# A Fourier-domain 3x3 mixing as 32-row products in four row groups

### What is the reference?

```python
# layer 0: routed 3x3 convolution of the group-normalised input
x = x + _L0_conv_ref(_gn(x), w_experts, bias, fc_w, fc_b)
# layer 1: 3x3 convolution of the two-dimensional spectrum
x = x + _L1_conv_ref(_gn(x), w_real, w_imag, b_real, b_imag)

def _L1_conv_ref(x, w_real, w_imag, b_real, b_imag):
    X = jnp.fft.rfftn(x, axes=(-2, -1))
    Xr, Xi = jnp.real(X), jnp.imag(X)
    wr, wi = (jnp.transpose(jnp.flip(w, axis=(-2, -1)), (1, 0, 2, 3)) for w in (w_real, w_imag))
    Yr = _rconv(Xr, wr) - _rconv(Xi, wi) + b_real[:, None, None]
    Yi = _rconv(Xr, wi) + _rconv(Xi, wr) + b_imag[:, None, None]
    return jnp.fft.irfftn(lax.complex(Yr, Yi), axes=(-2, -1))
```

### What was edited?

The strip's partitions are now ordered row by channel instead of channel by row behind the layer-0 convolution (by reordered convolution weights, constants and the output's addresses). The mixing weights then are block-diagonal with blocks of 32 partitions (2 rows x 16 channels), and each block is multiplied by itself: 32 rows of the array, the fields stationary, 64 columns of weights moving (both results side by side), four such products in four row groups to four PSUM banks. That makes 144 products per strip. ScalarE evicts both results, transposed, in one copy (1024 elements per partition), and single-precision products bring them back: four with the identity, four with the Hilbert matrix. They run one strip later, after the next strip's small products. Weights per strip shrink from 768 to 192 f32 words in the building, and the loads of them from 416 KB to 128 KB with four buffers instead of two. The 64 edge matrices (2 MB) are held in SBUF at the start and copied by GpSimd.

```diff
-        wring = sb("wring", [P, 2, 7, P])
+        wring = sb("wring", [P, UN, WJ])
+        whalf = wring[:].bitcast(F16)
+        wmix = whalf[:, :, 0:NW].rearrange("k v (t h n) -> k v t h n", t=3, h=2)
+        tcols = sb("tcols", [P, 2, 8, P])
...
-        cps = [ps(f"cps{i}") for i in range(4)]
+        tps = ctx.enter_context(nc.psum_tensor("tps", [P, 4 * W], F32))
+        cps = [tps[:, W * i:W * (i + 1)] for i in range(4)]
+        ybank = (pbf, pj)
...
# TensorE
+                def columns(k, u, count):
+                    v = u % 2
+                    pe.wait_ge(s["x_ready"], k + 2)
+                    pe.wait_ge(w_loaded[u], count)
+                    pe.wait_ge(s["t_copied"], k + 1)
+                    for sg in range(2):
+                        for p in range(2):
+                            for t in range(3):
+                                for n, (hs, hmv) in enumerate(PAIRS):
+                                    for q in range(4):
+                                        rows = slice(32 * q, 32 * q + 32)
+                                        o = W * q + 4 * C * (2 * sg + p)
+                                        last = nc.tensor.matmul(tps[:, o:o + 4 * C], x16[rows, v, t, hs, sg, p],
+                                                                wmix[rows, u, t, hmv], start=(t, n) == (0, 0),
+                                                                stop=(t, n) == (2, 2))
+                    last.then_inc(s["t_done"], 1)
+
+                def rows_back(k, u):
+                    v = u % 2
+                    yb = ybank[v]
+                    pe.wait_ge(s["t_copied"], k + 2)
+                    pe.wait_ge(s["yp_ready"], k + 1)
+                    for m in range(4):
+                        nc.tensor.matmul(yb[:, m * P:(m + 1) * P], tcols[:, v, 2 * m], idm[:], start=m == 0, stop=False)
+                    for sg in range(2):
+                        for p in range(2):
+                            o = (2 * sg + 1 - p) * P
+                            nc.tensor.matmul(yb[:, o:o + P], tcols[:, v, 2 * (2 * sg + p) + 1], hm[:, sg, p],
+                                             start=False, stop=False)
+                    pe.wait_ge(s["f_ready"], b + 2)
+                    nc.tensor.matmul(yb[:], wedge[:, u], f16[:].rearrange("k a b c -> k (a b c)"), start=False,
+                                     stop=True).then_inc(s["y_done"], 1)
+
                 def mix_turn(it):
                     for u in range(UN):
                         k = b * NS + it * UN + u
...
+                        columns(k, u, (b * IT + it + 1) * 16)
+                        if not (isinstance(it, int) and it == 0 and u == 0):
+                            rows_back(k - 1, (u - 1) % UN)
-                turns(pe, mix_turn)
+                turns(pe, mix_turn, peel_first=True)
+                rows_back(b * NS + NS - 1, UN - 1)
...
# ScalarE, in each turn of the mixing
-                        act.wait_ge(s["beta_done"], k + 1)
-                        nc.scalar.activation(bfull[:, v].rearrange("k a b c -> k (a b c)"), cps[v][:],
-                                             ACT.Copy).then_inc(s["bt_ready"], 1)
+                        act.wait_ge(s["t_done"], k + 3)
+                        act.wait_ge(s["y_done"], k + 3)
+                        nc.scalar.activation(tcols[:, v].rearrange("k m (q n) -> k q m n", q=4),
+                                             tps[:].rearrange("k (q m n) -> k q m n", q=4, n=2 * C)[:, :, 0:8],
+                                             ACT.Copy).then_inc(s["t_copied"], 1)
...
# VectorE, in each turn of the mixing: the unfolding comes one strip later
-                        if not (first and u == 0):
-                            unfold(k - 1, i - 1, 1 - v, (b * (NS // 2) + it * 2 + (u - 1) // 2 + 1) * 16)
+                        if not (first and u < 2):
+                            unfold(k - 2, i - 2, v, (b * (NS // 2) + it * 2 + (u - 2) // 2 + 1) * 16)
...
# VectorE, at the end of each image
+                    unfold(n * NS - NS - 2, NS - 2, 0, (n * (NS // 2) - NS // 2) * 16)
                     unfold(n * NS - NS - 1, NS - 1, 1, (n * (NS // 2) - NS // 2) * 16)
```

More of the change, by code:

```diff
@@ L44 @@
 EPS = 1e-5
-WJ = 6 * P + P // 2
+NW = 3 * 2 * 4 * C
+WJ = (NW + P) // 2
 SX = 64.0
@@ L81, in emit @@
         halo_loaded = [sem(f"halo_loaded{i}") for i in range(2)]
-        w_loaded = [sem(f"w_loaded{i}") for i in range(2)]
+        w_loaded = [sem(f"w_loaded{i}") for i in range(UN)]
         w_stored = [sem(f"w_stored{i}") for i in range(2)]
@@ L97, in emit @@
         g1m = sb("g1m", [P, P])
+        g1x = sb("g1x", [P, P])
+        g1n = sb("g1n", [P, P])
         ghm = sb("ghm", [P, 96])
@@ L147, in emit, with spare @@
         zt = xparts[:, 1].rearrange("k a b -> k (a b)")
[L148 to L154, removed]
+        def spare(slot, slots, words):
+            return x1[:, slot:slot + slots].rearrange("k a b c d -> k (a b c d)")[:, 0:words]
+        bases = spare(0, 2, 18 * 2 * C).rearrange("k (u t n) -> k u t n", u=3, t=6)
+        dpack = spare(2, 2, 18 * 2 * C).rearrange("k (r a e n) -> k r a e n", r=2, a=3, e=3)
+        dall = spare(5, 5, 18 * P).rearrange("k (r a e n) -> k r a e n", r=2, a=3, e=3)
+        wf = spare(10, 1, 24 * C).rearrange("k (v t n) -> k v t n", v=2, t=6)
+        grows = spare(18, 1, P)
+        emall = spare(20, 8, NS * P // 2).bitcast(F16).rearrange("k (j n) -> k j n", n=P)
+        emraw = spare(28, 3, NX * 3 * P).rearrange("k (x n) -> k x n", x=NX)
+        ehraw = spare(31, 1, NX * P)[0:96].rearrange("k (x n) -> k x n", x=NX)
         bdiag, brow = x1[0:32, 14, 0, 0], x1[0:32, 15]
+        border = x1[0:32, 17, 0, 0]
         def col(i, n=P):
@@ L173, in emit @@
         pj = ps("pj")
+        ybank = (pbf, pj)
         scratch = nc.dram_tensor("wj_scratch", [NS, P, WJ], F32, kind="Internal").ap()
         x5 = x.rearrange("b c (j d) n -> b j c d n", d=D)
-        o5 = out.rearrange("b c (j d) n -> b j c d n", d=D)
+        o5 = out.rearrange("b c (j d) n -> b j d c n", d=D)
         const_dmas = [
[L180 to L183, removed]
+            (emraw, e_main), (fcwt[:], fcw), (fcbt[:], fcb),
+            (dall, d_all.rearrange("(c d) r a e n -> d c (r a e n)", d=D)), (emall, em.rearrange("j k n -> k j n")),
+            (grows, gavg.rearrange("(c d) n -> d c n", d=D)),
+            (gfr[:], gf_raw), (fsel[:], fselt), (bdiag, brow_w), (brow, frow), (tr[:], trig), (hm[:], hmat), (h16[:], hmat16), (mod[:], modt.rearrange("(c d) t j -> d c (t j)", d=D)), (g1m[:], gavg),
+            (ghalo_raw, ghalo), (idm[:], ident), (selm[:], sel.rearrange("(c d) t n -> d c (t n)", d=D)), (sgm, sgn)]
         for t in range(3):
-            const_dmas.append((ehalo[2 * C * t:2 * C * (t + 1)],
+            const_dmas.append((ehraw[2 * C * t:2 * C * (t + 1)],
                                e_halo[2 * C * t:2 * C * (t + 1)].rearrange("(r c) x n -> c r x n", r=2)))
-        CONSTS = 16 * len(const_dmas)
+        CONSTS = 16 * (len(const_dmas) + 1)
         def turns(eng, body, peel_first=False, peel_last=False):
@@ L281, in mix_turn @@
                         sp.wait_ge(s["y_done"], b * NS + i + 1)
-                        sp.dma_start(wflat[:, u % 2, 0:WJ], scratch[i]).then_inc(w_loaded[u % 2], 16)
-                        if not (isinstance(it, int) and it == 0 and u < 3):
-                            store(b, i - 3, (u + 1) % 2)
+                        sp.dma_start(wring[:, u], scratch[i]).then_inc(w_loaded[u], 16)
+                        if not (isinstance(it, int) and it == 0):
+                            store(b, i - 4, u % 2)
                         if more:
@@ L314, in _ @@
                     pool.wait_ge(s["wh_ready"], it * UN + u + 1)
-                    nc.gpsimd.tensor_tensor(w16[:, v, 0:6, 1], wf[:, v], w16[:, v, 0:6, 0], ALU.subtract).then_inc(
-                        s["wj_built"], 1)
+                    nc.gpsimd.tensor_copy(wedge[:, v].rearrange("k (d o) -> k d o", d=D),
+                                          emall[:, it * UN + u].rearrange("k (o d) -> k d o", d=D))
+                    nc.gpsimd.tensor_tensor(w16[:, v, :, 1], wf[:, v].rearrange("k (a t) n -> k t a n", a=2),
+                                            w16[:, v, :, 0], ALU.subtract).then_inc(s["wj_built"], 1)
             def image(b):
-                pool.wait_ge(s["y_done"], b * NS + 2)
+                pool.wait_ge(s["y_done"], b * NS + 4)
                 settle(pool)
@@ L359, in _ @@
             pe.wait_ge(s["consts_loaded"], CONSTS)
-            nc.tensor.matmul(pf[:], bdiag, brow.rearrange("k a b c -> k (a b c)"), start=True, stop=True).then_inc(
+            pe.wait_ge(s["orders_built"], 1)
+            nc.tensor.matmul(pf[:], border, brow.rearrange("k a b c -> k (a b c)"), start=True, stop=True).then_inc(
                 s["bterm_mm"], 1)
             pe.sem_inc(s["conv_done"], 4)
-            pe.sem_inc(s["y_done"], 2)
+            pe.sem_inc(s["y_done"], 4)
```

(53 more changed lines are left out.)

41 lines of the change are left out of this document (23 added, 18 removed).

### Where does the old version spend its time?

One profiled execution on the slowest core, in us unless ns is written; L12 is line 12 of the kernel. 1 busy time (PEld: TensorE's weight loads), 2 busy tenths in 40 slices (PEclk: granted clock), 3 DMA queues, 4 the chain that ended last, 5 costly groups with the idle time before them and its releaser, 6 DMA issues.

```text
span 10119.2 us, 246631 instructions
## 1 busy us (share of the span) xinstructions
PE 9686.3 (96%) x67970; PEld 5875.5 (58%) x67970; DVE 8955.0 (88%) x26325; ACT 5707.6 (56%) x14658; POOL 462.3 (5%) x1637
## 2 busy tenths in 40 slices
PE   0899999999999999999999999999999999999999
PEld 0365574755647466474655747556475664746557
DVE  8898898988989898898988989889898888989888
ACT  1365573755647466474655737556374664746557
POOL 4100000000000000000000000000000000000000
PEclk9999999999999999999999999999999999999999
DMA  5455464554646445464554645545364454645534
GB/s 173 125 152 152 127 179 117 162 145 134 171 110 182 137 143 161 118 182 128 150 153 126 180 118 163 146 134 171 108 181 137 142 162 116 181 130 149 156 109 134
DMA packets 758897, 1477.93 MB, mean 146 GB/s; under 512 B 124928, under 2 KB 127152, under 8 KB 758528
## 3 DMA queue, kind: packets, MB, share of 16 engines
q1 hardware_dynamic: 758656, 1474.66, 51.5%
HBM read 1180.59 MB, written 295.70 MB: 146 GB/s over the span
## 4 chain that ended last, share of the span: by engine, by line
PE 44%; DVE 38%; issue 13%; DVEq 1%; POOL 1%; DMA 1%; ACT 1%; SPq 0%; ACTq 0%; POOLq 0%
PE cps L410 26%; PE cps L411 9%; DVE xparts L905 6%; DVE yp L715 6%; DVE bst L693 5%; DVE acc L888 3%; DVE acc L889 3%; DVE acc L894 3%; DVE acc L893 3%; PE pj L396 3%; DVE xparts L903 2%; DVE halo L720 2%; PE cps L485 2%; DVE halo L719 1%; PE cps L492 1%
## 5 line engine op out<-in xcount | busy, mean ns | idle before, releaser
L410 PE MATMUL cps<-xs,wc 128*128 128x512 f32 x6144 | 2833.0, 596 | 15.9 <-POOL halo L335 15.5
L485 PEld LDWEIGHTS cps<-wring,xparts 128*128 128x128 f16 x36864 | 2087.1, 98 | 363.8 <-issue 213.3
L485 PE MATMUL cps<-wring,xparts 128*128 128x128 f16 x36864 | 2251.0, 220 | 43.1 <-DVE xparts L905 9.8
L492 PE MATMUL cps<-xparts,wring 128*128 128x512 f16 x9216 | 2156.2, 379 | 0.0
L410 PEld LDWEIGHTS cps<-xs,wc 128*128 128x128 f32 x6144 | 1138.6, 189 | 1585.2 <-issue 1584.5
L549 ACT ACTIVATE yp<-cps 128x256 f32<-128x256 f32 x1024 | 648.8, 634 | 2387.2 <-PE cps L411 2387.2
L492 PEld LDWEIGHTS cps<-xparts,wring 128*128 128x128 f16 x9216 | 858.9, 98 | 845.7
L570 ACT ACTIVATE acc<-x,sm 128x256 f32 (+1 forms) x1024 | 615.2, 601 | 1274.5 <-DVE xparts L905 1274.5
L499 PEld LDWEIGHTS cps<-hm,halo 128*128 128x128 f32 x8192 | 1075.5, 192 | 147.3
L499 PE MATMUL cps<-hm,halo 128*128 128x128 f32 x8192 | 1079.5, 275 | 0.0
L411 PE MATMUL cps<-halo,wh 96*128 96x512 f32 x2048 | 1047.4, 592 | 0.0
(11 more groups left out here) (180 smaller groups left out, 11179.0 us busy)
## 6 DMA issues: line engine op xcount, KB each, us to landing
xs<-in_x SPq DMA_DIRECT2D x2048, 256.0 KB, 3.5
wring<-wj_scratch SPq DMA_DIRECT2D x1024, 416.0 KB, 3.1
out<-halo SPq DMA_DIRECT2D x1024, 256.0 KB, 2.9
halo<-in_x SPq DMA_DIRECT2D x3072, 64.0 KB, 2.6
wj_scratch<-wring SPq DMA_DIRECT2D x64, 384.0 KB, 2.3
wj_scratch<-in_em SPq DMA_DIRECT2D x1, 2048.0 KB, 10.7
x<-in_d_all SPq DMA_DIRECT2D x1, 1152.0 KB, 6.2
djt<-in_d_all SPq DMA_DIRECT2D x2, 384.0 KB, 7.2
```

The lines of the kernel that those rows point to most:

```text
L410: nc.tensor.matmul(cps[u][:], wc[:, t], xs[:, u // 2, u % 2, t:t + W], start=t == 0, stop=False)
L485: last = nc.tensor.matmul(cps[v][:, (2 * sg + p) * P:(2 * sg + p + 1) * P], x16[:, v, t, hs, sg, p], w16[:, v, 3 + t, hmv], start=(n, t) = ...
L492: nc.tensor.matmul(cps[2 + v][:], w16[:, v, t, hs], x16[:, v, t, hmv].rearrange("k a b c -> k (a b c)"), start=(n, t) == (0, 0), stop=False)
```

### What were the times without the change?

| what | us |
|---|---|
| median of 3 runs | 10134.15 (10125.1 to 10138.18) |
| the profiled execution, its own time | 10121.0 |
| its span | 10119.2 |
| TensorE busy | 9686.3 (96%) |
| VectorE busy | 8955.0 (88%) |
| ScalarE busy | 5707.6 (56%) |
| first products of the mixing (L485), busy | 2251.0 |
| second products of the mixing (L492), busy | 2156.2 |
| Hilbert products (L499), busy | 1079.5 |

### Did it help?

The edit hardly moved the run time (+0.47%).

The changed kernel takes 10178.74 us (median of 5 runs, 10176.53 to 10180.45) against 10134.15 us before: ratio 1.0047, 95% interval 1.0032 to 1.0061. It is slower by 0.47%, about 45 us; the forecast was 10,080 us.

The account below looks back on a forecast made before the run. The prediction took VectorE, not TensorE, to bound the mixing. Start -110 + 20, image ends +32 and mixing 0 to 30 summed to about -45 us: forecast 10,080 us, between 9,960 and 10,900, chance of faster 0.50.

Parts of the forecast that it names:

- TensorE work that is taken out there is not on the path: Mixing: VectorE, 97.61% busy, sets the strip of 5.1 to 5.2 us, so removing TensorE products there saves no time directly.
- The small products: Mixing: 144 small products replace two runs of 2.18 and 2.10 us, taking about 2.2 us if four row groups overlap.
- The way to the other side: Mixing: products don't overlap, run takes 3.9 us, strip some 6.8 us, kernel about 11,700 us; chance of slower overall 0.37.
- its 4.6 us of TensorE a strip: Mixing: TensorE's total per strip after the change if the row groups overlap, below VectorE's 5.2 us.
- eats the slack of about 0.4 us in that loop: Mixing: ScalarE's eviction before the remainders grows from 0.60 to 1.0 us, using up the slack; mixing 0 to +50 us.
- The boundaries: Each image's end: last strip brought back unoverlapped and two strips unfolded late, 16 x 2 = 32 us more.
- The start: Weight building: 3.75 us a strip falls to some 2 us, 110 us off, less about 20 us for constant load and reorderings.
- The sum: Whole kernel: -110 + 20 + 32 + 0 to 30, about -45 us.

### Why was the prediction wrong?

**The main cause.** The change made the mixing longer, not shorter, mainly because it lengthened ScalarE's eviction from 0.60 to 1.02 us in the one place where nothing could absorb it: between VectorE's last remainder of one strip and ScalarE's high parts for the next. TensorE was freed of 1303 us, and the mixing still got longer. The mixing stages grew by 75 us and the boundaries between images by 63 us, against 94 us saved at the start. With the eviction moved behind those high parts, all work kept, the mixing stages took 125 us less than in the changed kernel, and the kernel took 10052.57 us, 0.72% less than before the change instead of 0.47% more.

**"TensorE work that is taken out there is not on the path": right.** With two thirds of the f16 products left out of the kernel before, TensorE was busy 1982 us less and the kernel only 24 us faster (ratio 0.9975); the strip stayed at 5.244 us (5.246 us before). Only the last image, which takes no statistics, gained by it (5.059 to 4.842 us a strip).

**The small products: overlap right, size wrong on the safe side.** The forecast took 2.2 us for the 144 products if four row groups run at once. They took 1.35 us: 37.5 ns for each step of four, where a 128-column product alone had taken 2.18 us / 36 = 61 ns. One after the other at that rate per column they would have taken, by estimate, 144 x 30 ns = 4.4 us, so the row groups bring a factor of about 3.2. The Trainium skill, TensorE: Matmul & The Clock Gate, section "Measured speedup vs the span model", gives 3.07 for four row tiles with 512 moving columns. The trace, with 64, comes near it. The way to the other side that the prediction named, products that don't overlap, did not happen. (Its 27 ns and 3.9 us for that way don't follow from its row, which gives the 30 ns and 4.4 us; and its 4.6 us of TensorE a strip is 4.3 us by its own terms.)

**The step that failed: the eviction "eats the slack of about 0.4 us in that loop", so mixing costs 0 to 50 us.** In each strip VectorE's last remainder lets ScalarE go on, and the high parts that ScalarE makes behind the eviction let VectorE make the next remainders: a ring. The eviction's length was right (1.02 us, forecast 1.0) and the slack too (0.43 us in a strip of the kernel before). But a ring with no slack left was priced as almost free, with 0 to 30 us in the sum, and it became the bound. Averaged over whole turns of the loop, a strip of images 0 to 14 takes 5.275 us where it took 5.233 us, about 39 us in all. The last image, which has no statistics and had been bound by TensorE at 5.059 us, is bound by the same ring at 5.267 us, about 13 us. With half of the eviction left out, these fell to 5.205 and 4.844 us and the kernel to 10069.03 us (ratio 0.9949); with the full eviction moved out of the ring, to 5.206 and 4.600 us.

A second cost had no term in the prediction. In the first passes through the loop body of each image TensorE stopped for up to 2.0 us without a wait; that put 2.01 us on each image and 3.47 us on the last, about 34 us in all. More slack did not remove it (1.95 us an image with half of the eviction left out, 0.92 us with the eviction moved), but with a third of the small products it was gone (0.01 us) while the strip stayed at 5.278 us. The stops fall where instructions are loaded; that the loads cause them is not shown. About 11 us came back in the first strips of each image, so that the three make the 75 us.

The Trainium skill, TensorEngine Tiling (Array Packing), section "PSUM Bottleneck", warns that tiling speeds up TensorE but not the evacuation of PSUM, which may become the bottleneck. The trace agrees, with a difference: ScalarE was busy only 80.47 of 100 us of the mixing; the place of the copy in its order bound it, not its load.

**The boundaries: right in kind, half the size.** The forecast put 2 us on each for the late strips; it was 4.2 us. The next image's edge rows may only be loaded when the last stores have left the same buffer. With the unfolding of the last strip but one moved forward into a wait, 2.0 us came back (10140.43 us, ratio 1.0018); with a third of the small products, 0.6 us. The rest wasn't taken apart; the longer time from the last unfolding to the loads of the edge rows (4.5 against 3.3 us before, with one late store each) is part of it, and its cause stays open.

**The start: right.** Forecast -110 + 20 = -90 us, measured -93.9 us.

**Not foreseen: 13 us in the convolutions.** In 10 of 16 images of the changed kernel the first 3 to 6 us of the convolution ran at the lower level of TensorE's clock, 1.2 GHz; those convolutions took 238.2 to 239.7 us, the six others 236.7 to 237.1 us. Six products of one start took 5.48 us at a granted clock of 0.50, and 2.84 us at 1.00 in the start that was measured with the unfolding moved forward. The window of that start in the changed kernel (length; busy of PE, PEld, DVE, ACT, POOL; granted clock 0.50; DMA):

```profile
4571.50:4577.00 5.50, 5.50 (x7) 2.40 (x8) 0.00 (x0) 0.00 (x0) 0.48 (x3) 0.50 0.20 48
```

**The sum.** With mixing at 75 instead of 15 us, boundaries at 65 instead of 32 us and 13 us for the clock, -94 + 75 + 65 + 13 - 3 = +56 us in the profiled executions, where -45 us had been summed up (the forecast of 10,080 us is 54 us below the kernel before).

### What carries over to other kernels?

Before a saving on one engine is bought with a longer operation on another, follow the ring from one strip to the next through the engines' orders of work and see whether that operation stands on it; "it just fits the slack" is a cost, since the ring then sets the pace, above all in stages where the other engines have less to do. An eviction that is only needed a strip later belongs behind the work that the next strip waits for: that alone turned +0.47% into -0.72% here, and with the last strips' unfolding moved into an idle stretch -1.14%.

### What did the runs show of the hardware?

- A stream of weight loads and products of 32 rows x 128 columns with 64 moving columns, in four row groups, ran at 9.4 ns per pair (1.35 us for 144), each with its own weight load; one pair over 128 rows with 128 moving columns took 61 ns.
- Longer code seems to cost time in a loop, though no run isolates it: instruction loads grew from 2.59 to 4.77 MB; eight of them fell behind the first strip of each image's mixing (one before the change), all before strip 10, and in those strips TensorE stopped for 2.0 and 1.4 us in the middle of runs; with a third of the small products (3.31 MB, three loads there) the excess was gone. The Trainium skill, Runtime: NRT & Kernel Launch, section "Instruction fetch mechanics", says that the sequencer streams code in blocks of 256 instructions and that the cost at their borders is mostly hidden. At 144 loads and 144 products in 1.35 us such a block would last, by estimate, 1.2 us. The trace has 291 loads of 16.4 KB each; if they are what TensorE stopped for, the cost was not hidden here.
- TensorE spent 1150 us of the changed kernel at its lower clock (306 us before), 894 us of that in the mixing (130 us before), where it now waits for VectorE in each strip; the strips there did not get longer for it, since with 2108 us at the lower clock (a third of the small products) a strip still took 5.271 us.
